# Scaling the softmax rows on POOL between chopped weight splits, with the output-weight scales one pair earlier

### Which function is being tuned?

```python
mask = (abs(q_pos - kv_pos) < 32) | (q_pos < 16) | (kv_pos < 16)
q, k, v = (split_heads(layernorm(x) @ W) for W in (Wq, Wk, Wv))
attn = softmax(q @ k.T * 128 ** -0.5 + where(mask, 0, -inf))     # per head
x = x + merge_heads(attn @ v) @ Wo
h = gelu(layernorm(x) @ quant(w1).T + b1)
x = x + h @ quant(w2).T + b2
```

### What was edited?

- The multiplication of a softmax row by its reciprocal sum (`norm`) goes from ScalarE to POOL, in its order for each step.
- POOL's split of a head's weights, three operations of 768 columns, becomes nine of 256 columns, three after each `norm` of three steps of a phase, each with the scale as a per-partition operand. The projections wait for the part that they read, and the next load of weights starts when the last part is done.
- VectorE forms the maxima of the weights one step later in both phases; the transposition of the maxima goes from step 5 to step 7 of the odd phase, and the chain of scales and its broadcast go on in steps 0 and 1 of the next even phase. So the chain leaves the stretch ahead of the loop in part.
- The multiplication of the global rows by their reciprocal sums goes from VectorE to ScalarE.
- The scales of the output weights are formed in the odd phase of the last pair but one, with a transposition and a small matrix product on TensorE in place of POOL's reductions over partitions. POOL's twelve operations of the output-weight split stand one by one between the multiplications of the last pair, and the output projection waits for them three heads at a time.
- The sum over partitions for the feed-forward weights is a small matrix product in place of a POOL reduction.

```diff
@@ -313,7 +317,7 @@
...
                 if loads:
-                    sp.wait_ge(s_wsp, p * 2 + a + 3)
+                    sp.wait_ge(s_wlo, (p * 2 + a + 2) * 3)
                     load(p * 2 + a + 4, a)
...
@@ -345,21 +349,38 @@
...
-            def split(h, a, w, scales, projected):
-                pool.wait_ge(s_ch, scales)
-                pool.wait_ge(s_wsp, h)
-                if projected is not None:
-                    pool.wait_ge(s_pj, projected)
+            def split(h, a, w, which, i):
+                m, part = divmod(i, 3)
+                w = w[:, m, :, :].rearrange("p c n -> p (c n)")
+                by = iv[:, which, 1, a, m:m + 1]
+                hi = wsp[:, a, 0, m, :, :].rearrange("p c n -> p (c n)")
+                lo = wsp[:, a, 1, m, :, :].rearrange("p c n -> p (c n)")
+                if part == 0:
+                    pool.wait_ge(s_wlo, h * 3 - 3 + m)
+                    pool.sem_inc(s_due[1], 1)
+                    nc.gpsimd.tensor_scalar(wsc[:, m, :], w, by, None, ALU.mult).then_inc(s_wk, 1)
+                elif part == 1:
+                    nc.gpsimd.tensor_scalar(hi, w, by, None, ALU.mult).then_inc(s_wk, 1)
+                else:
+                    pool.wait_ge(s_wk, h * 6 - 4 + m * 2)
+                    nc.gpsimd.tensor_tensor(lo, wsc[:, m, :], hi, ALU.subtract).then_inc(s_wlo, 1)
+            def norm(n, b):
+                pool.wait_ge(s_rc, n + 1)
                 pool.sem_inc(s_due[1], 1)
-                w = w.rearrange("p m c n -> p m (c n)")
-                by = iv[:, 0 if projected is None else 1, 1, a, :].rearrange("p (m n) -> p m n", n=1).to_broadcast(
-                    [P, 3, KC * DH])
-                hi = wsp[:, a, 0, :, :, :].rearrange("p m c n -> p m (c n)")
-                lo = wsp[:, a, 1, :, :, :].rearrange("p m c n -> p m (c n)")
-                nc.gpsimd.tensor_tensor(wsc[:, :, :], w, by, ALU.mult).then_inc(s_wk, 1)
-                nc.gpsimd.tensor_tensor(hi, w, by, ALU.mult).then_inc(s_wk, 1)
-                pool.wait_ge(s_wk, h * 2)
-                nc.gpsimd.tensor_tensor(lo, wsc[:, :, :], hi, ALU.subtract).then_inc(s_wsp, 1)
+                nc.gpsimd.tensor_scalar(pr[:, b, 0:KEYS], pr[:, b, 0:KEYS], ri[:, b:b + 1], None, ALU.mult).then_inc(s_nm, 1)
+            def phase(p, a, splits):
+                for st in range(ST):
+                    norm(unit(p, a, st + 2), st % 2)
+                    if splits and st == 1:
+                        pool.wait_ge(s_ch, p * 9 + 16)
+                        pool.wait_ge(s_pj, blk(p, a, 0))
+                    if splits and st in (1, 2, 3):
+                        for i in range(3):
+                            split(p * 2 + a + 2, a, wst[:, a, :, :, :], 1, st * 3 - 3 + i)
...
@@ -382,29 +403,40 @@
...
             pool.wait_ge(s_mask, 16)
-            split(1, 1, wfirst[:, 1, :, :, :], 7, None)
+            pool.wait_ge(s_ch, 7)
+            for i in range(9):
+                split(1, 1, wfirst[:, 1, :, :, :], 0, i)
+            norm(0, 0)
+            norm(1, 1)
             with pool.Fori(0, LAST) as p:
-                for a in range(2):
-                    split(p * 2 + a + 2, a, wst[:, a, :, :, :], p * 9 + 16, blk(p, a, 0))
-            pool.wait_ge(s_gs, 2)
-            nc.gpsimd.partition_all_reduce(gs[:, 1:2], gs[:, 0:1], P, RMAX).then_inc(s_gsar, 1)
-            pool.wait_ge(s_womx, NPAIR + 2)
-            nc.gpsimd.partition_all_reduce(wo1[:, 1:2], wo1[:, 0:1], P, RMAX).then_inc(s_woar, 1)
-            pool.wait_ge(s_womx, NPAIR + 6)
-            pool.wait_ge(s_wsp, NH)
-            for i in range(WOP // 3):
+                phase(p, 0, True)
+                phase(p, 1, True)
+            pool.wait_ge(s_wlo, 3 * (NH - 1))
+            def wo(j):
+                i, part = divmod(j, 3)
                 hs = slice(i * 3, i * 3 + 3)
-                if i:
-                    pool.wait_ge(s_wopl, i * 3)
                 by = wos[:, hs].rearrange("p (m n) -> p m n", n=1).to_broadcast([P, 3, D])
-                nc.gpsimd.tensor_tensor(wsc[:, :, :], wo_st[:, hs, :], by, ALU.mult).then_inc(s_wopl, 1)
-                nc.gpsimd.tensor_tensor(wo_sp[:, 0, hs, :], wo_st[:, hs, :], by, ALU.mult).then_inc(s_wopl, 1)
-                pool.wait_ge(s_wopl, i * 3 + 2)
-                nc.gpsimd.tensor_tensor(wo_sp[:, 1, hs, :], wsc[:, :, :], wo_sp[:, 0, hs, :], ALU.subtract).then_inc(s_wopl, 1)
-            pool.wait_ge(s_tq, 2)
-            nc.gpsimd.partition_all_reduce(tq[:, :, 1], tq[:, :, 0], P, RADD).then_inc(s_tqar, 1)
+                if part == 0:
+                    if i:
+                        pool.wait_ge(s_wopl, i * 3)
+                    nc.gpsimd.tensor_tensor(wsc[:, :, :], wo_st[:, hs, :], by, ALU.mult).then_inc(s_wopl, 1)
+                elif part == 1:
+                    nc.gpsimd.tensor_tensor(wo_sp[:, 0, hs, :], wo_st[:, hs, :], by, ALU.mult).then_inc(s_wopl, 1)
+                else:
+                    pool.wait_ge(s_wopl, i * 3 + 2)
+                    nc.gpsimd.tensor_tensor(wo_sp[:, 1, hs, :], wsc[:, :, :], wo_sp[:, 0, hs, :], ALU.subtract).then_inc(s_wopl, 1)
+            for st in range(2 * ST):
+                if st + 2 < 2 * ST:
+                    norm(unit(LAST, 0, st + 2), st % 2)
+                if st == 0:
+                    pool.wait_ge(s_womx, NPAIR + 6)
+                if st < WOP:
+                    wo(st)
             pool.wait_ge(s_wo, 48)
...
@@ -449,12 +481,6 @@
...
-            def norm(p, a, t):
-                n = unit(p, a, t)
-                b = t % 2
-                act.wait_ge(s_rc, n + 1)
-                nc.scalar.activation(pr[:, b, 0:KEYS], pr[:, b, 0:KEYS], ACT.Copy, scale=ri[:, b:b + 1]).then_inc(s_nm, 1)
             def ohi(p, a, quad):
...
@@ -467,8 +493,6 @@
...
                     nc.scalar.activation(pt[:, s % 2, 0, :], tp[s % 2][:, 0:2 * P], ACT.Copy).then_inc(s_hi, 1)
-                    if s + 1 < ST or follows:
-                        norm(*((p, a, s + 1) if s + 1 < ST else (p + a, 1 - a, 0)))
                     if s == 0:
...
@@ -481,6 +505,9 @@
...
                         exp(*((p, a, s + 2) if s + 2 < ST else (p + a, 1 - a, s + 2 - ST)))
+                    if a == 1 and s == 0:
+                        act.wait_ge(s_gr, p + 1)
+                        nc.scalar.activation(ge[:, :], ge[:, :], ACT.Copy, scale=gri[:, :]).then_inc(s_gn, 1)
                     if s == 5:
...
@@ -524,7 +551,6 @@
...
             exp(0, 0, 1, wait=False)
-            norm(0, 0, 0)
             with act.Fori(0, LAST) as p:
...
@@ -689,25 +715,34 @@
...
-                if s == 0:
+                if s == 1:
+                    wolargest(NH - 4)
+                elif s == 2:
                     wolargest(NH - 2)
                     V.tensor_reduce(gs[:, 4:5], b1c[:, :], AX.X, ALU.max, apply_absolute_value=True).then_inc(s_gs, 1)
-                elif s == 1:
+                elif s == 3:
                     dve.wait_ge(s_womx, NPAIR)
...
                     dve.wait_ge(s_gs, 1)
-                    V.tensor_scalar(gs[:, 0:1], gs[:, 4:5], float(D), None, ALU.max).then_inc(s_gs, 1)
+                    V.tensor_scalar(lm[:, 1:2], gs[:, 4:5], float(D), None, ALU.max).then_inc(s_gs, 1)
                     dve.wait_ge(s_womx, NPAIR + 1)
-                    V.tensor_reduce(wo1[:, 0:1], woz[:, :], AX.X, ALU.max).then_inc(s_womx, 1)
-                elif s == 2:
-                    dve.wait_ge(s_woar, 1)
-                    V.tensor_scalar(wo1[:, 2:3], wo1[:, 1:2], TINY * TINY, None, ALU.max).then_inc(s_womx, 1)
-                    dve.wait_ge(s_gsar, 1)
-                    V.tensor_scalar(gs[:, 5:6].bitcast(I32), gs[:, 1:2].bitcast(I32), 0x7F800000, None,
+                    V.tensor_reduce(lm[:, 0:1], woz[:, :], AX.X, ALU.max).then_inc(s_womx, 1)
+                elif s == 4:
+                    dve.wait_ge(s_wt, 2 * NPAIR + 1)
+                    V.tensor_reduce(lx[:, :], tp[0][0:2, 2 * P:3 * P], AX.X, ALU.max).then_inc(s_lm, 1)
+                    dve.wait_ge(s_lm, 1)
+                    V.tensor_scalar(ld[:, :], identf[0:2, 0:2], lx[:, :], None, ALU.mult).then_inc(s_lm, 1)
+                elif s == 6:
+                    dve.wait_ge(s_wt, 2 * NPAIR + 2)
+                    V.tensor_copy(lb[:, :], tp[0][:, 3 * P:3 * P + 2]).then_inc(s_lm, 1)
+                    dve.wait_ge(s_lm, 3)
+                    V.tensor_scalar(wo1[:, 2:3], lb[:, 0:1], TINY * TINY, None, ALU.max).then_inc(s_womx, 1)
+                    V.tensor_scalar(gs[:, 5:6].bitcast(I32), lb[:, 1:2].bitcast(I32), 0x7F800000, None,
                                     ALU.bitwise_and).then_inc(s_gs, 1)
...
                                     ALU.bitwise_and).then_inc(s_womx, 1)
+                elif s == 7:
                     dve.wait_ge(s_gs, 3)
...
@@ -727,36 +762,39 @@
...
                 names = order(beside)
+                spreads = a == 0 and not final
                 for s in range(ST):
...
```

(86 more changed lines are left out.)

### What does the profiler show before the change?

One profiled execution on the slowest core, in us unless ns is written; L12 is line 12 of the kernel. 1 busy time (PEld: TensorE's weight loads), 2 busy tenths in 40 slices (PEclk: granted clock), 3 DMA queues, 4 the chain that ended last, 5 costly groups with the idle time before them and its releaser, 6 DMA issues.

```text
span 443.4 us, 12862 instructions
## 1 busy us (share of the span) xinstructions
PE 378.3 (85%) x4536; PEld 289.0 (65%) x4536; DVE 316.4 (71%) x983; ACT 277.4 (63%) x740; POOL 100.4 (23%) x90
## 2 busy tenths in 40 slices
PE   0389978988899899799889988999995889998797
PEld 0256656767576766586676757677774768895366
DVE  5967786777787677867777877678787626945872
ACT  1337875876688588758767885788776620043750
POOL 3404222240404041212404040412029500021100
PEclk9999999999999899989989998999997569999999
DMA  8602111101121020101111210100100050000002
GB/s 239 199 12 54 23 43 28 41 21 35 27 51 46 1 61 21 41 21 41 27 35 27 52 46 0 28 19 12 29 18 13 1 185 6 2 1 0 2 24 72
DMA packets 29515, 17.81 MB, mean 40 GB/s; under 512 B 7600, under 2 KB 29232, under 8 KB 29488
## 3 DMA queue, kind: packets, MB, share of 16 engines
q1 hardware_dynamic: 29488, 17.45, 14.5%
HBM read 11.67 MB, written 1.05 MB: 29 GB/s over the span
## 4 chain that ended last, share of the span: by engine, by line
PE 41%; ACT 19%; issue 18%; DVE 17%; DVEq 2%; DMA 1%; SPq 1%; ACTq 0%
PE pj L994 11%; PE pj L1190 10%; PE pj L1001 5%; PE oo L1053 4%; PE oo L1243 3%; ACT pt L469 3%; DVE am L592 3%; PE ss L1018 3%; ACT pr L449 2%; DVE q L658 2%; ACT ot L461 2%; ACT ge L441 2%; ACT q L441 2%; ACT v L441 2%; PE tp L1029 2%
## 5 line engine op out<-in xcount | busy, mean ns | idle before, releaser
L994 PE MATMUL pj<-xT,wsp 128*128 128x512 f16 x384 | 95.1, 384 | 14.7 <-DVE q L658 8.4
L456 ACT ACTIVATE pr<-pr,ri 128x208 f32<-128x208 f32 x128 | 59.4, 464 | 38.5 <-DVE ri L677 37.8
L739 DVE TENSOR_TENSOR pt<-tp,pt 128x256 f16<-128x256 f32 x128 | 53.0, 414 | 24.3 <-ACT pt L469 22.3
L359 POOL TENSOR_TENSOR wsc<-wst,iv 128x768 f32<-128x768 f32 x14 | 20.6, 1469 | 214.5 <-DVE scn L620 104.8
L469 ACT ACTIVATE pt<-tp 128x256 f16<-128x256 f32 x128 | 48.2, 377 | 32.7 <-PE tp L1030 32.6
L994 PEld LDWEIGHTS pj<-xT,wsp 128*128 128x128 f16 x384 | 33.7, 98 | 51.0 <-DVE q L658 11.8
L1018 PEld LDWEIGHTS ss<-k,q 128*128 128x128 f16 x1152 | 63.7, 101 | 1.9
L449 ACT ACTIVATE pr<-ssc,mn 128x208 f32<-128x208 f32 x128 | 59.3, 463 | 7.9 <-DVE mn L668 7.9
L1018 PE MATMUL ss<-k,q 128*128 128x128 f16 (+2 forms) x1152 | 63.5, 198 | 0.0
L668 DVE CUSTOM_DVE_ANT_0 ssc<-ss,mask,sc 128x208 f32<-128x208 f32 x128 | 54.1, 423 | 0.0
L1001 PE MATMUL pj<-wsp,xT 128*128 128x128 f16 x768 | 50.2, 224 | 0.8 <-DVE v L658 0.8
(11 more groups left out here) (146 smaller groups left out, 614.9 us busy)
## 6 DMA issues: line engine op xcount, KB each, us to landing
wo_st<-in_L_attn_Wo_dram SPq DMA_DIRECT2D x1, 2048.0 KB, 8.6
vext<-v SPq DMA_DIRECT2D x32, 64.0 KB, 2.0
wst<-in_L_attn_Wk_dram SPq DMA_DIRECT2D x14, 128.0 KB, 2.2
wst<-in_L_attn_Wq_dram SPq DMA_DIRECT2D x14, 128.0 KB, 2.2
wst<-in_L_attn_Wv_dram SPq DMA_DIRECT2D x14, 128.0 KB, 2.3
vext<-v SPq DMA_DIRECT2D x32, 48.0 KB, 1.9
x_sb<-_attn_hidden_states_dram SPq DMA_DIRECT2D x2, 512.0 KB, 5.0
vext<-v SPq DMA_DIRECT2D x32, 32.0 KB, 2.1
```

Source lines behind the costliest of these rows:

```text
L456: nc.scalar.activation(pr[:, b, 0:KEYS], pr[:, b, 0:KEYS], ACT.Copy, scale=ri[:, b:b + 1]).then_inc(s_nm, 1)
L739: V.tensor_tensor(pt[:, s % 2, 1, :], tp[s % 2][:, 0:2 * P], pt[:, s % 2, 0, :], ALU.subtract).then_inc(s_lo, 1)
L994: last = mm(pj[:, bank, :], wsp[:, a, lw, m, c, :], xT[:, c, lx, i * 512:(i + 1) * 512], start=n == 0, stop=n == len(passes) - 1)
```

### How long did it take before?

| | |
|---|---|
| median of 3 runs | 444.75 us (444.41 to 445.61) |
| the profiled execution | 445.24 us, its span 443.4 us |
| TensorE matmuls busy | 378.3 us (85%) |
| VectorE busy | 316.4 us (71%) |
| ScalarE busy | 277.4 us (63%) |
| POOL busy | 100.4 us (23%) |
| granted TensorE clock, mean | 0.958 |

### What happened to the run time?

The kernel now needs 11.6% more time.

The changed kernel takes 496.57 us (494.3 to 498.72) beside 444.65 us before (medians of four runs each): a ratio of 1.116, 95% interval 1.109 to 1.123. It is slower by 52 us. The profiled execution took 498.72 us, its span is 496.6 us.

What follows compares the result with a forecast made beforehand. TensorE was taken to set the pace, busy 36.93 of 41.00 us a pair. Gains 1.8 + 0.8 + 0.5 less 1.5 made 1.6 us a pair, 10 over six, perhaps 1 more in the last: 434 us, range 424 to 447.

Steps and rivals of the forecast that it cites:

- Cost of POOL's operations: POOL's work in a loop step: 208 columns about 0.4 us, three split pieces about 1.5 us, both fitting into 2.56 us.
- Late loads: Split ending near step 5 instead of 2 delays three weight loads, and VectorE's maxima may wait; charged 1.5 us a pair.
- Maxima wait: TensorE's wait for the weight maxima, 11.0 us in six waits, should go; gain 1.8 us a pair.
- Row wait: TensorE's wait for scaled softmax rows, 1.6 us a pair; half should go as ScalarE is relieved, 0.8 us a pair.
- Broadcast wait: The wait for the scale broadcast, 4.5 us in all, only moves; nothing entered in the sum.
- Clock: Fewer TensorE pauses give back about a third of the 1.6 us the clock costs, 0.5 us a pair.
- Last pair: The last pair, at a clock of 0.71 and bound by latency, may give 1 us more.
- The strongest rival: Late loads and rows queued behind POOL's split pieces stall TensorE over 3 us a pair: 452 us; slower given 0.22.

### Why was the prediction wrong?

The forecast was 434 us and faster; measured were 496.6 us. The main step that failed is the price of POOL's new operations, which were put at about half of what they took. The charge for late loads was too small as well, and two of the gains were read too large. The two costs, 35.5 and 22.5 us when each is taken away alone and 58.7 us together, are more than the 52 us of loss, since part of the gains stands against them.

- **Cost of POOL's operations, the main cause.** The prediction divided 1469 ns by 768 columns, took 1.9 ns a column, and got 0.4 us for a row and 1.5 us for three pieces of a split, so that both would fit into a step of 2.56 us. Measured were 0.80 us for a row and 0.92 + 0.92 + 0.67 = 2.51 us for the three operations on one piece, 3.33 us a round without a gap. Two things were wrong in that step. The 768-column operation was a TENSOR_TENSOR and the new ones are TENSOR_SCALAR, which is dearer on POOL (923 ns beside 614 for 256 columns); and an operation has a fixed part, so cutting it in three costs more (614 ns in place of 1469 / 3 = 490). Changing nothing but the form, from TENSOR_SCALAR to TENSOR_TENSOR with a broadcast scale, took the kernel from 496.6 to 461.1 us: 35.5 of the 52 us. The trace before had a sign of this, an addition of two full 256-column tensors on POOL at 792 ns:

```profile
L412 POOL TENSOR_TENSOR x_sb<-x_sb,b2r 128x256 f32<-128x256 f32 x8 | 6.1, 792 | 28.7 <-DVE xn L820 28.7
```

- **Late loads, the second cause.** The prediction charged 1.5 us a pair for loads that start later. In a steady pair the first load of the odd phase (the second head of the pair) was issued 15.3 us after the first eviction of that phase, where it had been 4.0 us before the change. With the loads after the fourth head left out, the changed kernel fell by 22.5 us, 3.7 us for each of six pairs. VectorE works in order: its wait for a load also holds the next reciprocal, by that POOL's row, and by that TensorE's transposition. With the POOL operations in the cheaper form and the split one step earlier in the odd phases, that load was issued after 10.1 us and not 12.5, and the kernel took 445.1 us instead of 461.1, as before the change.
- **Maxima wait.** TensorE's wait for the weight maxima was to vanish, as TensorE asks two steps later and VectorE answers one step later. It rose from 11.0 to 16.1 us, because VectorE now stood for the loads. The reasoning holds without that: with the cheaper form and the loads after the fourth head left out, steps 4 and 5 of the odd phase took 2.38 and 2.39 us instead of 4.50 and 3.22, and no such wait was left in the pairs.
- **Row wait.** TensorE's wait for the scaled rows was read as 1.6 us a pair, of which half was to go with ScalarE's 464 ns. The 11.3 us are those of the whole span, and 7.3 us of it lie behind the start of the last pair; a steady pair had 0.7 us, less than the gain that was counted:

```profile
PE tp L1029 <- ACT pr L456: 0.7, 2, 0.4
```

  In the changed kernel the wait became 49.8 us on POOL. With the cheaper form and the late loads left out it was 0.5 us in a steady pair and 11.4 us in all, so hardly any of the counted gain was there.
- **Broadcast wait.** The wait for the scales was to move only. The weight load that waits for them stood 10.7 us instead of 4.5 in all: step 0 of the even phase (the first head of a pair) grew from 2.39 to 3.49 us and stayed at about 3.5 us or more in the steady pairs of every kernel in which the chain of scales was moved. This cost was left out of the sum.
- **Clock.** A gain of 0.5 us a pair was expected, as a third of 1.6 us that the clock was said to cost. In the kernel before, one pair ran at full clock and took 40.66 us, and a later one at 0.96 took 40.94, though TensorE was busy 1.3 us longer in it; between these two the clock cost 0.3 us, less than the gain that was counted:

```profile
76.12:116.78 40.66, 35.58 (x489) 27.01 (x488) 30.72 (x103) 30.43 (x87) 9.40 (x7) 1.00 0.14 34
157.71:198.65 40.94, 36.87 (x489) 28.25 (x488) 30.75 (x103) 30.61 (x87) 9.41 (x7) 0.96 0.14 34
```

  In the changed kernel each of the six loop pairs had a stretch at the lower of the two levels, with a granted clock of 0.93 to 0.97 over the pair.
- **Last pair.** 1 us was counted, 1.5 us measured; but the last pair but one, where the output-weight scales now lie over TensorE's work, took 44.63 instead of 36.42 us. With the cheaper form and loads one step sooner it took 40.4 us, 3.9 more than before, against 3.3 us that the last pair then gained. This cost was left out of the sum; no run changes it alone.
- **The strongest rival** was named with the right mechanisms, late loads and rows queued behind pieces, at 3 us a pair and 452 us. The measured loss was 6.7 to 9.0 us a pair. Its price stood beside 0.4 us for a row and 1.5 us for three pieces, which are far below the measured 0.80 and 2.51 us.

Part of the gains shows where both main costs are gone: with the cheaper form and the loads after the fourth head left out, the kernel took 437.9 us, ratio 0.982 (0.977 to 0.987), and a steady pair 38.3 us instead of 40.9. That kernel has less to do than the one before, and five of its six loop pairs ran at full clock; the one at 0.96 took 39.97 us. With all loads in place no gain was reached: 445.1 us, ratio 1.000.

The Trainium skill, Perfetto Trace Analysis, section Optimizing GPSIMD Operations, says: "Prefer implementations on other engines where possible." The traces agree for this row scaling, 802 ns on POOL, 534 ns in the cheaper form, beside 464 ns on ScalarE.

### What carries over to other kernels?

Price an operation that moves to another engine by a row of that engine with the same instruction form and nearly the same width; from one wide row of another form neither the fixed part nor the rate can be had. Read a wait from the stage that it is to be saved in, not from the span divided by the pairs. Then add up the engine's whole round per step, not its share of the span: POOL was 49% busy and still set the pace. When work is chopped and spread, ask what its last piece releases: a buffer that comes free some steps later is a load that lands as much later, and the in-order engine that waits for it stops everything queued behind. The trace may then name the last link of that chain: 3.00 us of TensorE stood under a POOL operation of 0.53 us, where VectorE had waited 3.55 us for a load.

### What did the runs show of the hardware?

- On POOL, multiplying by a per-partition scale took 802 ns (208 columns) and 923 ns (256 columns) as TENSOR_SCALAR, and 534 and 614 ns as TENSOR_TENSOR with the scale broadcast; the latter with 768 columns took 1469 ns in the kernel before. From 614 to 1469 ns over 512 columns gives 1.67 ns a column and a fixed part of about 187 ns for TENSOR_TENSOR, an estimate that also gives the 534 ns at 208 columns; the two TENSOR_SCALAR widths alone give an estimate of 2.5 ns a column and about 280 ns.
- The Trainium skill, GPSIMD Engine Reference, section Engine selection, puts two-input operations at about half of VectorE's speed and says that "1-input is roughly line-rate". The measurement differs: the operation with one tensor input was the slower one, 923 beside 614 ns, and the measurement decides.
- POOL's 140 us of added work hardly slowed VectorE: its operation that forms the low part of a transposed row took 418 ns beside 414 before. The Trainium skill, Perfetto Trace Analysis, section Optimizing Scalar/DVE Operations, warns that the two engines share a read port; no run here shows a cost of it beyond these 4 ns.
- With the row scaling back on ScalarE, TensorE paused for 4.0 us, up to 215.5 us. The granted clock was still 1.00 from 213.0 to 215.5 us, and 0.50, the lower level of 1.2 GHz, from 217 to 220 us, after TensorE had gone back to work; six matmuls took 2.74 instead of 1.47 us there.
